# Moving one small piece of the shared FFN from the odd to the even slot of a sandwich transformer layer

## The diff under test

The odd slot has the large piece 9 of the unit before and small pieces 0 to 4; the even slot has small pieces 5 to 7, the split and the large piece 8. Piece 4 moves to place 0 of the even slot, and what was in the even slot's places 0 to 4 moves one place on, into places 1 to 5.

```diff
-        ODD = [[9], [0], [1], [2], [3], [4]]
-        EVEN = [[5], [6], [7], ["split"], [8], []]
+        ODD = [[9], [0], [1], [2], [3], []]
+        EVEN = [[4], [5], [6], [7], ["split"], [8]]
```

## What the kernel has to compute

```python
x = x + _layernorm(_L0_attn_ref(_layernorm(x), Wq, Wk, Wv, Wo, Wg1, Wg2, norm_weight))
h = _layernorm(x)                                   # 4096 tokens x 256
# shared FFN, inner width 1024
shared = jax.nn.silu(h @ w_gate) * (h @ w_up) @ w_down
# top-2 of 8 experts, inner width 512 each
combined = ...
x = x + _layernorm(combined + shared)
```

## The kernel as it stood

| what | us |
|---|---|
| median of 3 runs | 1183.19 (1181.66 to 1183.42) |
| profiled execution, its own time | 1183.88 |
| span of the profiled execution | 1182.0 |
| TensorE busy | 931.0 (79%) |
| VectorE busy | 753.6 (64%) |
| GpSimd busy | 602.8 (51%) |
| ScalarE busy | 557.5 (47%) |
| slots from 408.23 to 490.62 (even, odd, even, odd) | 20.52, 21.81, 19.13, 20.93 |
| TensorE busy in these four slots | 17.04, 17.96, 16.11, 18.51 |

### Its profile

One profiled execution on the slowest core, in us unless ns is written; L12 is line 12 of the kernel. 1 busy time (PEld: TensorE's weight loads), 2 busy tenths in 40 slices (PEclk: granted clock), 3 DMA queues, 4 the chain that ended last, 5 costly groups with the idle time before them and its releaser, 6 DMA issues.

```text
span 1182.0 us, 27599 instructions
## 1 busy us (share of the span) xinstructions
PE 931.0 (79%) x7856; PEld 649.3 (55%) x7857; DVE 753.6 (64%) x1917; ACT 557.5 (47%) x1121; POOL 602.8 (51%) x912
## 2 busy tenths in 40 slices
PE   4467888978888897888888777659999999999600
PEld 2245666655665665666666556226666666666400
DVE  4857787778768787877877755933333333343296
ACT  4345556556555555555565443014444444444222
POOL 1165656656565655656565531024555555555267
PEclk9578999999999999999999989569999999999855
DMA  6011212122112211122021110083111111111272
GB/s 237 26 43 59 81 33 90 58 65 73 49 62 67 71 58 63 57 64 83 31 90 59 40 52 19 10 260 107 56 56 53 58 55 57 57 58 54 67 285 89
DMA packets 59197, 87.16 MB, mean 74 GB/s; under 512 B 6814, under 2 KB 46000, under 8 KB 59024
## 3 DMA queue, kind: packets, MB, share of 16 engines
q1 hardware_dynamic: 52336, 68.89, 17.7%
q0 software_dynamic: 6816, 17.71, 4.8%
HBM read 61.41 MB, written 26.08 MB: 74 GB/s over the span
## 4 chain that ended last, share of the span: by engine, by line
PE 50%; DVE 18%; POOL 12%; issue 9%; ACT 6%; DMA 3%; SPq 1%; POOLq 1%; ACTq 0%; DVEq 0%
PE bank L507 38%; DVE sd L1079 3%; PE bank L771 3%; POOL small L1442 2%; DVE sg L1047 2%; PE bank L578 2%; PE bank L635 2%; POOL small L1439 2%; PE bank L595 2%; DVE hot_t L1307 1%; POOL small L1437 1%; DMA shared_d<-ysh 1%; PE bank L748 1%; DVE aT L1038 1%; DVE small L1172 1%
## 5 line engine op out<-in xcount | busy, mean ns | idle before, releaser
L507 PE MATMUL bank<-w1s,eT 128*128 x852 | 198.0, 383 | 3.0 <-DVE eT L1333 3.0
L507 PE MATMUL bank<-rT,wF 128*128 128x256 f16 x1536 | 188.9, 275 | 13.3 <-DVE sg L1047 8.0
L1343 DVE SCALAR_TENSOR_TENSOR eg<-bank,exp_scale,eg 128x512 f32<-128x512 f32 x71 | 53.3, 750 | 196.5 <-PE bank L507 196.5
L507 PEld LDWEIGHTS bank<-rT,wF 128*128 128x128 f16 x1536 | 146.8, 98 | 41.2 <-DVE sg L1047 13.4
L507 PEld LDWEIGHTS bank<-w1s,eT 128*128 128x128 f16 x852 | 83.9, 98 | 90.6 <-issue 6.6
L507 PE MATMUL bank<-w2s,eaT 128*128 x852 | 104.7, 273 | 0.7 <-issue 0.7
L1510 POOL DMA_INDIRECT picked_d<-res,sidx x71 | 71.4, 1006 | 66.1 <-POOL sidx L1506 60.8
L507 PE MATMUL bank<-wA,xT 128*128 128x512 f16 x384 | 98.8, 412 | 5.0 <-DVE wA L1022 5.0
L507 PE MATMUL bank<-wF,aT 128*128 128x256 f16 x768 | 88.9, 273 | 17.4 <-DVE aT L1038 17.4
L1483 POOL DMA_INDIRECT got<-rows_d,gidx x71 | 70.5, 993 | 58.8 <-POOL gidx L1479 57.1
L1415 POOL TENSOR_TENSOR small<-small,c 128x16 f32<-128x16 f32 x32 | 93.4, 2919 | 2.7
(11 more groups left out here) (205 smaller groups left out, 1941.4 us busy)
## 6 DMA issues: line engine op xcount, KB each, us to landing
stage<-in_L_ffn_w SPq DMA_DIRECT2D x48, 512.0 KB, 3.5
w1s<-picked_d SPq DMA_DIRECT2D x8, 1024.0 KB, 10.8
xin<-in_L_attn_x SPq DMA_DIRECT2D x32, 128.0 KB, 2.1
res_d<-x SPq DMA_DIRECT2D x32, 128.0 KB, 1.7
rows_d<-rows SPq DMA_DIRECT2D x32, 128.0 KB, 1.8
shared_d<-ysh SPq DMA_DIRECT2D x32, 128.0 KB, 1.8
cx<-res_d SPq DMA_DIRECT2D x8, 512.0 KB, 8.9
cs<-shared_d SPq DMA_DIRECT2D x8, 512.0 KB, 9.4
```

Source lines behind the costliest of these rows:

```text
L507: last = nc.tensor.matmul(bank, left, right, start=i == 0, stop=i == len(steps) - 1)
L1343: nc.vector.scalar_tensor_tensor(eg[:, i % 2, :], (A1, A3)[i % 2][:, :], exp_scale[:, bass.ds(e, 1), 2:3].rearrange("p a b -> p (a b)"), e ...
```

## Forecast, written ahead of the run

TensorE, waiting at each slot's end for latency chains, was taken as the bound: 7 x 3.1 + 7 x 2.05 = 36 us, about 1 us for draining slots, less 2 us for VectorE; forecast 1218 us, range 1203 to 1230.

## Measured

Change in run time: +7.6%.

The changed kernel takes 1274.03 us (median; 1271.77 to 1275.88), the kernel before 1183.31 us next to it: ratio 1.0764, 95% interval 1.0739 to 1.079. It is 91 us slower; 35 were forecast.

The account below looks back on a forecast made before the run.

Parts of the forecast that it names:

- the odd slot would save nothing: Odd slot's end: TensorE already waits 1.19 us for oT and 1.91 us for rows; piece 4's 1.3 us becomes longer waits.
- The 2 us that the forecast took off for VectorE: A deduction of 2 us from the predicted loss, because VectorE is rid of piece 4 in front of y.
- the even slots would lose their filler: Even slot's end: piece 8 would start behind oT instead of before it and stand before the next slot's transposes.
- +3.1 us: One even slot kind: the rows transposes start at 473.9 instead of 470.83, counted 7 times.
- +2.05 us: Other even slot: the rows transposes already waited 1.19 us for rows, 1.03 us more, so less is added; counted 7 times.
- 0.74 us after oT: Even slot's end: time from oT's end to the low half written on VectorE, when piece 8 could start.
- 2.65 us net: Piece 8's time on TensorE at the even slot's end, taken to run from 468.03 to 470.7 after the change.
- The rival that the forecast named: Odd slot's end paced by VectorE and ScalarE: each slot pair gains about 0.5 us, 1175 us; chance of faster 0.05.

## Looking back

### Why the prediction missed the size and had the direction right

The main cause, with its number: the change put the split behind ScalarE's copy oT and behind VectorE's update of the state, so TensorE stands idle for 3.4 to 4.0 us ahead of the large piece 8, where it waited 0.9 to 1.1 us before. The order and its waits cost 39 us: so much slower than before (1224.05 against 1185.2 us) was the changed kernel when unread matmuls filled all its long waits and the granted clock was 1.00 in the slots read. The other 50 us go with TensorE's clock, which without the unread matmuls is at 1.2 GHz behind the longer waits (1274.03 against 1224.05 us). The two add up to the measured 91 us within 2 us.

- The forecast said that the odd slot would save nothing, as its end is paced by latencies that do not contain piece 4. That held. TensorE's wait for oT there grew from 1.19 to 2.80 us as the 1.3 us of piece 4 went; the odd slots changed by +0.89 and -0.38 us. The 2 us that the forecast took off for VectorE, rid of piece 4, did not come: the two odd slots together lost 0.5 us, 7 times 3.6 us.
- The forecast said that the even slots would lose their filler: +3.1 us for one kind and +2.05 us for the other, from piece 8 standing in front of the next slot's transposes. At full clock that held in size. With all long waits of TensorE filled by unread matmuls and the granted clock at 1.00, the two were 3.02 and 2.00 us longer than before. The whole sum at full clock was forecast as 35 us and measured as 39 us.
- For the +2.05 us the match is in part luck, as the path in that slot was another one. The forecast had piece 8 begin 0.74 us after oT, behind the low half. In fact the low half waited for VectorE's update of the state, and piece 8 began 1.2 us after oT, with the waits filled too; but oT itself ended 17.0 us after the slot's start in place of 17.3, and what follows piece 8 was a little shorter than forecast.
- The step that failed is the price of piece 8: "2.65 us net" was taken from a row at the full clock and used behind a wait that had become three times as long. In the changed kernel piece 8 follows a wait of 3.36 us (3.94 in the next even slot) and takes 5.30 us; the same 24 matmuls of piece 9 right behind it take 2.78 us. That is 2.5 us in 12 of the 14 even slots and 1.3 us in the last two, 33 us. The remaining 17 us are left for the other short stretches at 1.2 GHz (16 transposes in 1.91 us, 12 matmuls in 2.77 us, the transposes behind piece 8); they were not added up one by one. The forecast carried no term for the clock at all, and its range ended 44 us too low.
- That this is the clock, brought on by idle time, and not a longer chain, is shown by adding work: 28 unread matmuls ahead of piece 8 made the kernel 30 us faster than the change (1244.44 us), and piece 8 took 2.79 us again. With the other long waits filled as well it was 50 us faster (1224.05 us), with no dependency taken away. The Trainium skill, in "TensorE: Matmul & The Clock Gate", section "HAM oscillation — how this bites in real kernels", tells of a kernel in which the wait before each burst of matmuls throws the array back to 1.2 GHz, burst by burst; the trace agrees, with the granted clock of 0.50 over piece 8 in 12 even slots of 14.
- The two halves of the change are unequal. With only the split and piece 8 moved back by one place (pieces 4 to 7 where they were), the kernel took 1255.36 us, 70 us over before. With only pieces 4 to 7 moved (the split beside piece 7, piece 8 in the place it had) it took 1213.97 us, 28 us over; 1194.39 us when its waits were filled. The parts do not simply add (98 against 91 us).
- The rival that the forecast named, an odd slot paced by VectorE and ScalarE working through piece 4, is worth 0.38 us in one odd slot of two and nothing in the other.
- The other odd slot's +0.89 us, which stayed at full clock too, is read from the timelines alone; no run kept its parts apart. 0.46 us come at the slot's start: TensorE now waits 0.41 us there for the low half of rT (L1099). The rest lies in GpSimd's chain to rows. VectorE, rid of piece 4, starts its 1.28 us pass over the expert's weights (L1072) directly behind the statistics, and GpSimd's tiny L1457 then takes 1.11 us in place of 0.19, while L1462 further on gets shorter by 0.49. GpSimd's timeline at the end of the same slot, before and after:

```profile
448.98 0.19 POOL L1457 TENSOR_SCALAR small<-small 128x1 f32<-128x1 f32 x1 [1.56 <-DVE small L1221]
...
450.03 0.75 POOL L1462 TENSOR_SCALAR small<-small 128x1 f32<-128x1 f32 x1 [0.21 <-POOL small L1459]
```

```profile
501.13 1.11 POOL L1457 TENSOR_SCALAR small<-small 128x1 f32<-128x1 f32 x1 [1.56 <-DVE small L1221]
...
503.10 0.26 POOL L1462 TENSOR_SCALAR small<-small 128x1 f32<-128x1 f32 x1 [0.20 <-POOL small L1459]
```

VectorE's pass, which began at 449.37, behind L1457, in the kernel before, began at 500.91, ahead of it, after the change; L1457 ended at 502.24, the pass at 502.19. The Trainium skill, in "SBUF — State Buffer", section "Summary: rules for kernel authors", tells that where a VectorE instruction has two inputs in SBUF and a GpSimd one reads SBUF, the one that issues second waits until the first is done; L1072 has two such inputs, and the durations agree with that.

### What to carry to other kernels

Evenly filled slots are no aim in themselves: ask of each piece of work which wait it fills and what its own input waits for. A large piece that stands in front of the next stage's first work must have its inputs early. And a forecast that lengthens waits of TensorE has to price the matmuls behind them at both clock levels, as here, where a wait grew from about 1 to 3.4 us and the 24 matmuls that followed took 5.30 in place of 2.79 us. A change that adds unneeded matmuls in such a wait shows in one run what the clock takes.

### What the runs showed of the hardware

- The low clock can come back regularly: in 12 of the 14 even slots of the changed kernel piece 8 ran at a granted clock of 0.50, and piece 9, 5.8 to 6 us after its start, took 2.78 to 2.83 us, as at the full clock.
- Filling one wait leaves the low clock behind the others. With the waits ahead of piece 8 and behind piece 3 filled, a wait of 2.12 us was followed by 12 matmuls in 2.76 us, and one of 1.91 us by 12 of 512 columns in 4.45 us (2.76 at full clock). Waits of 1.91 us at the ends of the odd slots in the kernel before were followed by 16 transposes in 1.05 us, at the full clock, so the length of the one wait does not decide it alone.
- More work was faster: with 994 more matmuls (8850 against 7856), all unread, the kernel with filled waits gained 50 us on the change.
